# Routed experts of an MoE layer: weights become the stationary operand of the gate and up products

### Which function is being tuned?

```python
def _swiglu(x, w1, w2, w3):
    return jax.nn.silu(x @ w1) * (x @ w2) @ w3
...
def body(acc, ws):
    w1, w2, w3, g = ws
    return (acc + _swiglu(xf, w1, w2, w3) * g[:, None], None)
routed_out, _ = jax.lax.scan(body, jnp.zeros_like(xf), (routed_w1, routed_w2, routed_w3, gf))
return shared_out + routed_out.reshape(x.shape)
```

### Which lines change?

In the gate and up products the operands change places. A 128-column block of the weights is stationary, and the 128 rows of the tile move. The product comes out transposed, hidden index in the partitions, so the four transposes of the hidden rows per turn are gone. The high and low parts of the hidden rows are made from SBUF instead of from a PSUM bank, and the two banks that become free let the gate and up products alternate between two pairs of banks. The down products of turn r-1 follow the gate and up products of turn r.

```diff
@@ ScalarE
-                ev.activation(r_silu[j], ps[:, j, 0:RH], ACT.Silu, scale=inv[:, 8:9]).then_inc(s["r_silu_done"], 1)
+                ev.activation(r_silu[j], ps[:, 4 * par + j, 0:RH], ACT.Silu, scale=inv[:, 8:9]).then_inc(s["r_silu_done"], 1)
...
-                act.wait_ge(s["rh_full"], r + 1)
-                ev.activation(r_hh[0][par], ps[:, 4 + par, :], ACT.Identity).then_inc(s["rh_high"], 1)
+                act.wait_ge(s["r_h_done"], 2 * r + 2)
+                ev.activation(r_hh[0][par], r_h[par], ACT.Identity).then_inc(s["rh_high"], 1)
...
             def routed(r, par):
                 x_high(r + 1, 1 - par)
                 gated(r, par)
-                h_high(r - 1, 1 - par)
-                y_out(r - 2, par)
+                h_high(r, par)
+                y_out(r - 1, 1 - par)
@@ VectorE
-                v.tensor_tensor(r_hh[1][par], ps[:, 4 + par, :], r_hh[0][par], ALU.subtract).then_inc(s["rh_low"], 1)
+                v.tensor_tensor(r_hh[1][par], r_h[par], r_hh[0][par], ALU.subtract).then_inc(s["rh_low"], 1)
...
                 x_low(r + 1, 1 - par)
                 gated(r, par)
-                h_low(r - 1, 1 - par)
+                h_low(r, par)
@@ TensorE
                 pe.wait_ge(s["rx_low"], r + 1)
+                if free:
+                    pe.wait_ge(s["r_h_done"], 2 * r - 2)
                 for j in range(2):
-                    if free:
-                        pe.wait_ge(s["r_h_done"], 2 * r + j - 1)
                     e = experts[j]
-                    for n, (x, w) in enumerate(((0, 0), (0, 1), (1, 0))):
-                        for k in range(KD):
-                            at_ = (2 * j + k) * P
-                            i = mm(ps[:, j, :], r_x[x][par][:, at_:at_ + P], weights_at(e, w * EXPERT + k * 2 * RH, 2 * RH),
-                                   start=(n == 0 and k == 0), stop=(n == 2 and k == KD - 1))
+                    for c in range(2 * RH // P):
+                        for n, (x, w) in enumerate(((0, 0), (0, 1), (1, 0))):
+                            for k in range(KD):
+                                at_ = (2 * j + k) * P
+                                i = mm(ps[:, 4 * par + j, c * P:(c + 1) * P],
+                                       weights_at(e, w * EXPERT + k * 2 * RH + c * P, P), r_x[x][par][:, at_:at_ + P],
+                                       start=(n == 0 and k == 0), stop=(n == 2 and k == KD - 1))
                     i.then_inc(s["ab_full"], 1)
-
-            def h_transposed(r, par, free=True):
-                if free:
-                    pe.wait_ge(s["rh_low"], r - 1)
-                pe.wait_ge(s["r_h_done"], 2 * r + 2)
-                for k in range(2 * RH // P):
-                    i = nc.tensor.transpose(ps[:, 4 + par, k * P:(k + 1) * P], r_h[par][:, k * P:(k + 1) * P], ident)
-                i.then_inc(s["rh_full"], 1)
...
+            def routed(r, par):
+                up_experts, down_experts = experts_of(r), experts_of(r + (-1))
                 x_transposed(r + 1, 1 - par)
                 gate_up(r, par, experts=up_experts)
-                down_experts = experts_of(r - 2)
-                h_transposed(r - 1, 1 - par)
-                routed_down(r - 2, par, free, experts=down_experts)
+                routed_down(r + (-1), 1 - par, experts=down_experts)
```

More of the change, by code:

```diff
@@ L280, in moe_layer @@
             "raw_in_early a_full silu_done h_done hh_high hh_low y_full y_in0 y_in1 y_done y2_stored0 y2_stored1 "
-            "xs_in0 xs_in1 rx_full rx_high rx_low ab_full r_silu_done r_h_done rh_full rh_high rh_low "
+            "xs_in0 xs_in1 rx_full rx_high rx_low ab_full r_silu_done r_h_done rh_high rh_low "
             "ry_full ry_done ys_stored0 ys_stored1 "
@@ L669, in _ @@
                 gated(r, r % 2)
-                if r == 1:
-                    for par in range(2):
-                        act.wait_ge(s[f"y2_stored{par}"], 16 * (B_FIRST // 2))
+                if r < 2:
+                    act.wait_ge(s[f"y2_stored{r}"], 16 * (B_FIRST // 2))
+                h_high(r, r % 2)
                 if r >= 1:
-                    h_high(r - 1, (r - 1) % 2)
-                if r >= 2:
-                    y_out(r - 2, r % 2, stored=False)
+                    y_out(r - 1, 1 - r % 2, stored=r >= 3)
             def routed(r, par):
@@ L686, in _ @@
             gated(NR - 1, 1)
-            h_high(NR - 2, 0)
-            y_out(NR - 3, 1)
             h_high(NR - 1, 1)
@@ L1111, in gated @@
                     dve.wait_ge(s["r_silu_done"], 2 * r + j + 1)
-                    v.scalar_tensor_tensor(out=r_h[par][:, j * RH:(j + 1) * RH], in0=ps[:, j, RH:2 * RH], scalar=der[:, D_RHS:D_RHS + 1],
+                    v.scalar_tensor_tensor(out=r_h[par][:, j * RH:(j + 1) * RH], in0=ps[:, 4 * par + j, RH:2 * RH], scalar=der[:, D_RHS:D_RHS + 1],
                                            in1=r_silu[j], op0=ALU.mult, op1=ALU.mult).then_inc(s["r_h_done"], 1)
@@ L1122, in _ @@
             gated(0, 0)
+            h_low(0, 0)
             def routed(r, par):
@@ L1132, in _ @@
             gated(NR - 1, 1)
-            h_low(NR - 2, 0)
             h_low(NR - 1, 1)
@@ L1492, in _ @@
                     x_transposed(r + 1, (r + 1) % 2)
-                gate_up(r, r % 2, free=r >= 1)
+                if r == 1:
+                    pe.wait_ge(s["y_done"], B_FIRST + 1)
+                gate_up(r, r % 2, free=r >= 2)
                 if r == 1:
@@ L1496, in _ @@
                 if r >= 1:
[L1497 to L1502, removed]
+                    routed_down(r - 1, 1 - r % 2, free=r >= 3)
+            def routed(r, par):
+                up_experts, down_experts = experts_of(r), experts_of(r + (-1))
                 x_transposed(r + 1, 1 - par)
                 gate_up(r, par, experts=up_experts)
-                down_experts = experts_of(r - 2)
-                h_transposed(r - 1, 1 - par)
-                routed_down(r - 2, par, free, experts=down_experts)
+                routed_down(r + (-1), 1 - par, experts=down_experts)
             pairs(pe, routed, 4, NR - 2)
@@ L1511, in _ @@
             gate_up(NR - 1, 1)
-            h_transposed(NR - 2, 0)
-            routed_down(NR - 3, 1)
-            h_transposed(NR - 1, 1)
             routed_down(NR - 2, 0)
+            pe.wait_ge(s["r_h_done"], 2 * NR - 2)
             up(B_FIRST, 0)
```

### What does the profiler show before the change?

How to read it: one execution, slowest core, us unless ns; L and a number is a source line. 1 busy time by engine, 2 the same in 40 slices (tenths; PEclk the granted TensorE clock), 3 DMA queues, 4 the chain that set the end, 5 groups by cost and what they waited for, 6 DMA issues and landing times.

```text
span 801.0 us, 15781 instructions
## 1 busy us (share of the span) xinstructions
PE 657.0 (82%) x5756; PEld 431.5 (54%) x5757; DVE 533.9 (67%) x989; ACT 300.3 (37%) x503; POOL 201.9 (25%) x175
## 2 busy tenths in 40 slices
PE   0674849769769778899996999899999999998870
PEld 0444546556556554565553555566666666654430
DVE  4788678788788748866885888744545444435664
ACT  1231233313213232333331667555555555532220
POOL 1231222132132010177770000000000000057774
PEclk9987879898898899999998999999999999999996
DMA  8880101011010016358455100233333333246474
GB/s 283 279 274 1 53 2 54 3 52 54 0 52 27 2 53 208 124 178 276 169 172 164 54 27 1 79 106 105 114 111 116 105 105 113 74 146 204 148 248 119
DMA packets 78205, 89.17 MB, mean 111 GB/s; under 512 B 5576, under 2 KB 73552, under 8 KB 78160
## 3 DMA queue, kind: packets, MB, share of 16 engines
q1 hardware_dynamic: 71264, 71.33, 27.6%
q0 software_dynamic: 6176, 16.79, 6.3%
q10 hardware_dynamic: 720, 0.41, 0.2%
HBM read 47.61 MB, written 40.90 MB: 110 GB/s over the span
## 4 chain that ended last, share of the span: by engine, by line
PE 36%; DVE 27%; POOL 18%; issue 11%; ACT 3%; DMA 2%; ACTq 0%; SPq 0%; DVEq 0%; POOLq 0%
PE ps L1453 13%; POOL arena L512 8%; POOL rows_by_slot L501 8%; PE ps L1475 7%; DVE global_q L764 3%; DVE arena L1083 3%; PE ps L1228 2%; DVE softmax_max L811 2%; PE ps L1255 2%; DVE softmax_sum L845 2%; PE ps L1462 2%; PE ps L1431 2%; DVE work L919 2%; ACT arena L637 2%; PE ps L1290 2%
## 5 line engine op out<-in xcount | busy, mean ns | idle before, releaser
L512 POOL DMA_INDIRECT arena<-routed_by_slot,slots x64 | 65.4, 1021 | 287.4 <-DMA routed_by_slot<-work 268.2
L1453 PE MATMUL ps<-arena,work 128*128 x480 | 110.1, 379 | 0.8 <-DVE work L1107 0.8
L1372 PE MATMUL ps<-shared_w_high,work 128*128 128x256 f16 x512 | 79.8, 280 | 27.8 <-ACT work L618 13.9
L618 ACT ACTIVATE work<-work 128x512 f16<-128x512 f32 x64 | 40.3, 630 | 124.8 <-DVE work L919 124.8
L1358 PE MATMUL ps<-xn_T_high,shared_w_high 128*128 128x512 f16 x256 | 78.7, 390 | 3.5 <-DVE slots L992 2.7
L1358 PE MATMUL ps<-xn_T_high,shared_w_low 128*128 128x512 f16 x256 | 78.7, 390 | 0.0
L1372 PEld LDWEIGHTS ps<-shared_w_high,work 128*128 128x128 f16 x512 | 48.5, 100 | 55.0 <-ACT work L618 19.2
L1358 PE MATMUL ps<-xn_T_low,shared_w_high 128*128 128x512 f16 x256 | 77.6, 385 | 0.0
L501 POOL DMA_INDIRECT rows_by_slot<-arena,slots x64 | 63.9, 999 | 51.9 <-DVE slots L992 32.7
L1453 PEld LDWEIGHTS ps<-arena,work 128*128 128x128 f16 x480 | 47.0, 98 | 48.8 <-issue 1.2
L1112 DVE SCALAR_TENSOR_TENSOR work<-ps,w_derived,work 128x256 f32<-128x256 f32 x80 | 38.7, 484 | 46.3 <-ACT work L652 46.3
(11 more groups left out here) (199 smaller groups left out, 1237.8 us busy)
## 6 DMA issues: line engine op xcount, KB each, us to landing
arena<-in_L_ffn_routed_w_dram SPq DMA_DIRECT2D x48, 256.0 KB, 4.8
rows_by_slot<-zeros SPq DMA_DIRECT2D x1, 10240.0 KB, 34.7
work<-rows_by_slot SPq DMA_DIRECT2D x40, 256.0 KB, 2.7
routed_by_slot<-work SPq DMA_DIRECT2D x40, 256.0 KB, 2.2
arena<-_attn_hidden_states_dram SPq DMA_DIRECT2D x8, 512.0 KB, 4.4
x_plus_attention<-arena SPq DMA_DIRECT2D x8, 512.0 KB, 3.2
work<-x_plus_attention SPq DMA_DIRECT2D x8, 512.0 KB, 6.5
plus_shared<-work SPq DMA_DIRECT2D x6, 512.0 KB, 3.2
```

What stands on the lines that cost most here:

```text
L512: pool.indirect_dma_start(out=picked[:, k, t, :], out_offset=None, in_=ys_dram, in_offset=bass.IndirectOffsetOnAxis(ap=slots[:, k, t:t + 1 ...
L618: ev.activation(s_hh[0][q], s_h[q], ACT.Identity).then_inc(s["hh_high"], 1)
L1372: i = mm(ps[:, 4 + 2 * par + t // 2, (t % 2) * D:(t % 2 + 1) * D], s_hh[x][q][:, t * P:(t + 1) * P], w3[w][:, c, :], start=(c == 0 and j = ...
L1453: i = mm(ps[:, j, :], r_x[x][par][:, at_:at_ + P], weights_at(e, w * EXPERT + k * 2 * RH, 2 * RH), start=(n == 0 and k == 0), stop=(n == 2 ...
```

### What were the times without the change?

| what | before |
| --- | --- |
| time, median of 3 runs | 800.9 us (800.48 to 803.12) |
| profiled execution, span | 801.0 us |
| PE busy | 657.0 us (82%) |
| DVE busy | 533.9 us (67%) |
| ACT busy | 300.3 us (37%) |
| POOL busy | 201.9 us (25%) |
| gate and up matmuls, L1453 | x480, 110.1 us, 379 ns of one |
| down matmuls, L1475 | x480, 59.0 us, 273 ns of one |
| Silu, L652 (ACT) | 128x256, 473 ns of one, two per turn |
| gated product, L1112 (DVE) | 128x256, 484 ns of one, two per turn |
| high part of x and of h, L647 and L656 (ACT) | 128x512, 589 and 597 ns of one |
| low part of x and of h, L1107 and L1117 (DVE) | 128x512, 690 and 691 ns of one |
| output rows, L662 (ACT) | 128x512, 687 ns of one |
| gather, L512 (POOL) | x64, 65.4 us |

### Did it help?

Run time went up by 11.6%.

The changed kernel takes 893.9 us (893.06 to 895.01, 4 runs) beside 800.7 us for the kernel before, a ratio of 1.116 (95% interval 1.114 to 1.119). It is 93 us slower, where 12 us faster was forecast.

The account below looks back on a forecast made before the run. TensorE was taken to bound the routed stage: per turn, 0.44 us of transposes removed less 0.15 us for 48 smaller matmuls saves 0.29 us, about 12 us over 40 turns, giving 789 us, range 783 to 797 us.

Parts of the forecast that it names:

- 12 us faster: Whole kernel: a turn of the routed stage saves 0.29 us, and 40 turns save about 12 us.
- That TensorE bounds the routed stage, and that its time goes to the end in full: Routed stage: TensorE is busy for all of a 40 us window; the whole saving lies on the path to the end.
- That 48 gate and up matmuls with a weight load each cost 57 ns apiece: Gate and up products: 48 matmuls of 128 columns at 57 ns take 2.74 us, 0.15 us more than before.
- the forecast 4.5 us: Routed stage: the time of one turn after the change, beside 4.77 us before.
- the 57 ns: Attention's value products: ten steps of two matmuls take 1.14 us, 57 ns each, taken as the gate and up price.
- the sum: Per turn: 0.44 us of transposes removed less 0.15 us for 48 matmuls saves 0.29 us, about 12 us over 40 turns.
- That ScalarE, VectorE and the banks don't take over: Routed turn: 2.2 us and some tenths of evictions fit TensorE's 4.5 us; ScalarE has 2.8 us; bank pairs alternate.
- The sentence on the strongest way to a slower kernel: Routed loop: register-address loads above 70 ns a matmul or branch stalls add half a microsecond per turn, 809 us; slower 0.11.
- the forecast of 789 us: Whole kernel: the predicted time after the change, with a range of 783 to 797 us.

### Why was the prediction wrong?

- **That TensorE bounds the routed stage, and that its time goes to the end in full: right, but inside TensorE the bound moved from the array to the instruction sequencer.** A turn (two tiles) took 4.77 us before and 7.2 us after. The whole stage, from its first gate and up product to its last down product, took 192.7 us before and 285.2 us after, 92.5 of the 93 us by which the kernel became slower; 12 us faster had been forecast. The four transposes of the hidden rows, 0.44 us in a turn, are indeed gone.
- **That 48 gate and up matmuls with a weight load each cost 57 ns apiece: wrong, and this is the step that failed.** They cost 84 ns apiece, which is 1.3 of the 2.7 us that a turn took more than the forecast 4.5 us. The main cause of the slow-down is that TensorE's instruction sequencer became the bound. The weight blocks stand at an offset that depends on the tile's expert, so each new block costs the sequencer a register operation of 46 ns, with about 125 ns from one such operation to the next. Cutting 12 products of 512 columns into 48 of 128 raised their number from 8 to 32 in a turn, from 320 to 1280 in the kernel. With all products of a tile at one block's address, that is 2 operations in a turn, and the number and form of the matmuls kept (the output is another one then), they took 56 ns apiece and the kernel 811.4 us, 82.5 us less than the changed kernel. With the addresses reduced so in one tile of each two it took 831.4 us.
- **Why the 57 ns misled.** It was read from the value products of the attention, at 257 us. The matmul was of the right form, but that stretch is written out without a loop, at fixed addresses: the register operations of its line run from 132.9 to 231.7 us and none is near. In their loop there were 64 of them, and 64 shorter ones of 32 ns, to 192 matmuls, and there the same pairs of matmuls start up to 0.23 us apart, where the stretch that was read has 0.11 us:

```profile
139.27 0.39 PE L1228 MATMUL ps<-attn_w_high,xn_T_high 128*127 128x128 f16 x2
139.50 0.28 PE L1228 MATMUL ps<-attn_w_low,xn_T_high 128*127 128x128 f16 x2
139.62 0.28 PE L1228 MATMUL ps<-attn_w_high,xn_T_low 128*127 128x128 f16 x2
```

The price was right for the matmul and said nothing on its address. The register operations under the gate and up line, 320 of 46 ns, stood in the trace of before as well.

- **A second cost that the sum left out: the lost lead.** Each turn reads the experts' offsets into registers by two table loads of 0.54 us, and every second turn ends with the loop's branch. Before, the sequencer was about 2 us ahead of its matmuls, and both cost nothing. After the change it was hardly ahead at the down products, and TensorE stood idle for 1.29 or 0.80 us ahead of the transposes, 1.05 of the 2.7 us; the last 0.4 us are transposes and down products that ran a little slower. With one of the two loads left out in the loop the kernel took 871.6 us, 22.3 us less. This loss overlaps the 82.5 us above, since fewer address computations also bring a part of the lead back.
- **That ScalarE, VectorE and the banks don't take over: right.** They were about as busy as before, and the chain over two turns is TensorE and "issue" alone.
- **The sentence on the strongest way to a slower kernel named the mechanism, 48 loads at a register's address that feed TensorE too slowly, but sized it at 0.5 us per turn more than counted and 809 us, and gave slower a chance of 0.11.** It was 2.6 us per turn (893.9 less 789, over 40 turns). The other half of that sentence, a stall at each branch back of a longer loop body, is a small part: in the 17 turns that end with the branch (208 ns) TensorE idled 0.48 us longer ahead of the transposes than in the others, about 8 us in all by that difference, and the branch is as old as the kernel before, where the lead hid it. With 48 matmuls still in each turn of the body and only their addresses made alike, the kernel fell to 811.4 us. Nor is the exchange of the operands a part of it: the kernel before with its 12 products cut into 48, rows still stationary, took 898.1 us, with 1280 register operations too.
- **What stays open.** With one address for each tile the kernel was still 22 us above the forecast of 789 us. The trace puts that into idle stretches ahead of the transposes, in which the table loads run, 0.6 us in turns that end with the branch and 0.2 us in the others, and into the transposes behind them, 0.65 us in place of 0.43. Moving one load behind the gate and up products made it 822.2 us, not faster: the load took 0.87 us there, and the lead over short matmuls is about 1 us. Why the load was longer there is open. No run has one address and one load, or no branch, so the shares of the loads and of the branch in the 22 us are not shown apart.

The Trainium skill, "Advanced Engine Details and Errata", section "Sequencer and Instruction Queues", says that a sequencer pushes engine instructions into a queue and executes control instructions itself. The traces agree: before the change TensorE went on with queued matmuls while the sequencer, about 2 us ahead, ran a table load of 0.54 us. "DMA: Bandwidth & Descriptors" of the Trainium skill, section "Latency and other measured facts", gives a floor of about 600 ns for a table load; by the traces here it is 0.54 us, near it but below, and the measurement decides.

### What carries over to other kernels?

Where an operand's address depends on a value read at run time, count the distinct addresses, not only the matmuls: here each cost the sequencer about 125 ns with its matmul, which a product of 512 columns (216 ns) hides and one of 128 columns (56 ns) does not. Before cutting large products into small ones, read the sequencer's own instructions under the line that is cut, and take the price of the new form from a stretch that has the same ones. A lead of the sequencer is what hides loads of registers and branches; when it was gone here, all of them stood in the path at once, and with a table load at another place the kernel took the same 893.4 us.

### What was not expected of the hardware?

- The step from one address computation to the next was about 125 ns, although the register operation is 46 ns and a weight load with its matmul 56 ns. That is more than the two one behind the other; what fills the rest isn't shown. The kernel before had the same steps, hidden by its longer matmuls: eight register operations of its down products in 0.9 us.
- The same table load took 0.54 us in most places and 0.8 to 1.0 us in most turns where it was issued behind 48 short matmuls (1.66 us at the longest in that run).
- Forty-eight matmuls of 128 moving rows with a weight load each ran at 56 ns apiece, 2.68 us for 48, beside 2.59 us for 12 products of 512 columns. The form that was in question is nearly free.
